# Recasting the first 25 microseconds of a fused transformer block: batch order, split weights, loads by batch, four dummy products

### What does this kernel compute?

```python
# x: 8 batches x 256 tokens x 256; c: 8 x 256; wmod: 256 x 1536
mod = (silu(c) @ wmod).reshape(8, 6, 1, 256)
sa, ca, ga, sb, cb, gb = (mod[:, i] for i in range(6))
ga, gb = (sign * maximum(abs, 0.25) of each)
h = layernorm(x) * (1 + ca) + sa
x = x + ga * attention(h)
h = layernorm(x) * (1 + cb) + sb
x = x + gb * ffn(h)           # 8 experts, two of them per token, and a shared one

def attention(h):
    Q, K, V = split(h @ c_attn_w + c_attn_b, 3)
    S = Q @ K.T * SCALE
    base = softmax(Q[:, :128] @ K[:, :128].T * SCALE)
    ctx = base @ V[:, :128]
    bias = tanh(ctx * gate) @ K[:, :128].T * (SCALE * layer_weight)
    return softmax(S + bias) @ V @ c_proj_w + c_proj_b
```

### What was edited?

The loads go by batch: batch 0, the first third of the modulation weight, batch 1, then the Q and K part of the weight by itself and the V part by itself. Statistics are taken for batch 0 and for batch 1 apart; batch 0 is normalised ahead of batch 1's statistics, and batches 2 and 3 are taken up behind batch 1's split. ScalarE runs a first exponential on a constant between its DMA issues, and the one of c ahead of the last three issues. The Q and K weight is split in two parts, one for each half of the products, and the first half is multiplied alone, ahead of batch 1's transposes. Four products of the identity with itself stand between batch 0's transposes and those products. The first scores of batch 0 move ahead of the weight fold. The three loads of the shared expert's last weight now count on the semaphore of the two before them.

```diff
 def sp_setup(sp):
+    qkv = w_qkv.rearrange("(k p) n -> p k n", p=P)
+    sp_first_x(sp, 0)
+    sp_mod(sp, 0, s_wmod0_in)
+    sp_first_x(sp, 1)
+    sp.dma_start(q3[:, :, 0:2 * D], qkv[:, :, 0:2 * D]).then_inc(s_wqkv_in, 16)
+    sp.dma_start(q3[:, :, 2 * D:], qkv[:, :, 2 * D:]).then_inc(s_wproj_in, 16)
+    sp.dma_start(p3, w_proj.rearrange("(k p) n -> p k n", p=P)).then_inc(s_wproj_in, 16)
+    for j in range(1, MCH):
+        sp_mod(sp, j, s_wmod_in)
...
 def act_setup(act):
     act.dma_start(cT[:], c_t.rearrange("(k p) b -> p k b", p=P)).then_inc(s_c_in, 16)
+    act.wait_ge(s_const, 1)
+    act.activation(lw[:, 5:6], minus_half[:, 0:1], ACT.Exp)
     act.dma_start(cols[:, 0:3 * KD], b_cols).then_inc(s_cols_in, 16)
     act.dma_start(cols[:, 3 * KD:3 * KD + 1], gate_col).then_inc(s_cols_in, 16)
+    act.wait_ge(s_c_in, 16)
+    act.activation(cS[:], cT[:], ACT.Exp, scale=-1.0).then_inc(s_c_exp, 1)
...
-    act.activation(wqk[0][:], q3[:, :, 0:2 * D], ACT.Copy).then_inc(s_whi, 1)
+    for m in range(KD):
+        act.activation(qk_part(wqk[0][:], m), qk_part(q3, m), ACT.Copy).then_inc(s_whi, 1)
...
+def qk_part(w, m):
+    return w[:, :, 0:2 * D].rearrange("p k (h m n) -> p k h m n", h=2, m=KD)[:, :, :, m, :]
...
+def pe_spin(pe, times):
+    for _ in range(times):
+        pe.matmul(HB[1][:, 0:P], ident[:], ident[:], start=True, stop=True)
...
 # scalar
     act_h(act, 0)
-    act_h(act, 1)
-    act_lw(act)
-    act_fold(act)
+    act_wcam(act)
     act.wait_ge(s_cols_ready, 3)
     act_qk(act, 0, 0)
+    act_lw(act)
+    act_h(act, 1)
+    act_fold(act)
     act_qk(act, 0, 1)
     act_kl(act, 0)
     act_fold_hi(act)
...
 # vector
+    dve_ln1_stats(dve, 0)
     dve_silu(dve)
-    dve_ln1_stats(dve, 0)
     dve_normalise(dve, 0)
+    dve_ln1_stats(dve, 1)
+    dve_sacol(dve)
+    dve_wqk(dve, 0)
+    dve_h(dve, 0)
+    dve_wqk(dve, 1)
+    dve_cols(dve)
     dve_normalise(dve, 1)
-    dve_wqk(dve)
-    dve_sacol(dve)
-    dve_cols(dve)
-    dve_h(dve, 0)
     dve_wcam(dve)
-    dve_ln1_stats(dve, 1)
     dve_h(dve, 1)
     dve_lw(dve)
+    dve_ln1_stats(dve, 2)
     dve_normalise(dve, 2)
     dve_normalise(dve, 3)
     dve_max(dve, 0, False)
...
 # tensor
     pe_modcol(pe)
     pe_xt(pe, 0)
+    pe_spin(pe, 4)
+    pe_qk(pe, 0, (0,))
     pe_xt(pe, 1)
     pe_fold_in(pe)
-    pe.wait_ge(s_wlo, 1)
-    pe_qk(pe, 0)
+    pe_qk(pe, 0, (1,))
+    pe_s1(pe, 0)
     pe_fold(pe)
-    pe_s1(pe, 0)
     pe_qk(pe, 1)
```

More of the change, by code:

```diff
@@ L189, in adaln_block @@
         s_wrt_in = sem("wrt_in")
-        s_wsd_in = sem("wsd_in")
+        s_xb1_in = sem("xb1_in")
         s_esum_done = sem("esum_done")
@@ L499, in pool_rstd2, with dve_stats @@
             pool_rstd(pool, s_var2, p + 1, mv2[:, :, 1], rs2[:], s_rstd2, 2 * p)
-        def dve_stats(dve, p, bst, mv, spare, stats, var, at):
-            for b, u in pair_of(p):
+        def dve_stats(dve, batches, nth, bst, mv, spare, stats, var, at):
+            for u, b in enumerate(batches):
                 for t in range(TT):
@@ L505, in dve_stats @@
             last.then_inc(stats, 1)
-            dve.wait_ge(stats, 2 * p + 1)
+            dve.wait_ge(stats, 2 * nth + 1)
             dve.memset(spare[:], 0.0).then_inc(stats, 1)
-            for j in range(at, at + 2 * TT):
+            for j in range(at, at + len(batches) * TT):
                 last = dve.bn_aggr(mv[:, j, :], bst[:, j, :])
@@ L514, in dve_ln2_stats @@
             dve.wait_ge(s_x1_ready, 2 * p + 2)
-            dve_stats(dve, p, bst2, mv2, spare2, s_stats2, s_var2, 0)
+            dve_stats(dve, (2 * p, 2 * p + 1), p, bst2, mv2, spare2, s_stats2, s_var2, 0)
         def dve_h2(dve, b):
@@ L814, in sp_setup, with sp_mod, sp_first_x @@
             def sp_setup(sp):
[L815 to L819, removed]
+                qkv = w_qkv.rearrange("(k p) n -> p k n", p=P)
[7 more added lines that the diff above has]
+                    sp_mod(sp, j, s_wmod_in)
+            def sp_mod(sp, j, into):
+                sp.dma_start(wmod_s[:, :, ms(j)], w_mod[:, ms(j)].rearrange("(k p) n -> p k n", p=P)).then_inc(into, 16)
+            def sp_first_x(sp, b):
+                sp.dma_start(res[:, b], x_in[b].rearrange("(t p) d -> p t d", p=P)).then_inc((s_x0_in, s_xb1_in)[b], 16)
             def sp_x(sp, first, after, into):
@@ L830, in sp_later @@
                 for j, (f, m) in enumerate(FT):
-                    sp.dma_start(d3[0:m, j, :], sh_down_t[f:f + m, :]).then_inc(s_wsd_in, 16)
+                    sp.dma_start(d3[0:m, j, :], sh_down_t[f:f + m, :]).then_inc(s_wrt_in, 16)
             def sp_modrow(sp):
@@ L884, in act_setup, with act_wcam @@
                 act.dma_start(bprow[:], b_proj.partition_broadcast(B)).then_inc(s_cols_in, 16)
-                act.wait_ge(s_c_in, 16)
-                act.activation(cS[:], cT[:], ACT.Exp, scale=-1.0).then_inc(s_c_exp, 1)
                 act.wait_ge(s_wqkv_in, 16)
-                act.activation(wqk[0][:], q3[:, :, 0:2 * D], ACT.Copy).then_inc(s_whi, 1)
+                for m in range(KD):
+                    act.activation(qk_part(wqk[0][:], m), qk_part(q3, m), ACT.Copy).then_inc(s_whi, 1)
+            def qk_part(w, m):
+                return w[:, :, 0:2 * D].rearrange("p k (h m n) -> p k h m n", h=2, m=KD)[:, :, :, m, :]
+            def act_wcam(act):
+                act.wait_ge(s_wproj_in, 32)
                 act.activation(wv[0][:, :, 0:P], q3[:, :, 2 * D:2 * D + P], ACT.Copy).then_inc(s_whi, 1)
@@ L905, in act_later @@
             def act_later(act):
-                act.wait_ge(s_wrt_in, 32)
+                act.wait_ge(s_wrt_in, 32 + 16 * len(FT))
                 for name, dst in later:
@@ L910, in act_later_down @@
             def act_later_down(act):
-                act.wait_ge(s_wsd_in, 16 * len(FT))
+                act.wait_ge(s_wrt_in, 32 + 16 * len(FT))
                 for j, (f, m) in enumerate(FT):
@@ L929, in dve_sacol, with dve_wqk @@
                 dve.tensor_scalar(sacol[:, KD:2 * KD, :], mt[:, KD:2 * KD, :], 1.0, None, ALU.add).then_inc(s_sacol_ready, 1)
-            def dve_wqk(dve):
-                dve.wait_ge(s_whi, 1)
-                dve.tensor_tensor(wqk[1][:], q3[:, :, 0:2 * D], wqk[0][:].bitcast(F32), ALU.subtract).then_inc(s_wlo, 1)
+            def dve_wqk(dve, m):
+                dve.wait_ge(s_whi, 1 + m)
+                dve.tensor_tensor(qk_part(wqk[1][:], m), qk_part(q3, m), qk_part(wqk[0][:], m).bitcast(F32), ALU.subtract).then_inc(s_wlo, 1)
             def dve_wcam(dve):
-                dve.wait_ge(s_whi, 2)
+                dve.wait_ge(s_whi, KD + 1)
                 dve.tensor_tensor(wv[1][:, :, 0:P], q3[:, :, 2 * D:2 * D + P], wv[0][:, :, 0:P].bitcast(F32),
@@ L940, in dve_fold_lo @@
             def dve_fold_lo(dve):
-                dve.wait_ge(s_whi, 3)
+                dve.wait_ge(s_whi, KD + 2)
                 dve.tensor_tensor(wv[1][:, :, P:P + D], bank(TR[1]), wv[0][:, :, P:P + D].bitcast(F32), ALU.subtract).then_inc(s_wlo, 1)
@@ L1030, in pe_fold_in @@
             def pe_fold_in(pe):
-                pe.wait_ge(s_wqkv_in, 16)
+                pe.wait_ge(s_wproj_in, 32)
                 for j in range(KD):
@@ L1041, in pe_fold @@
                 pe.wait_ge(s_wvt_ready, 1)
-                pe.wait_ge(s_wproj_in, 16)
+                pe.wait_ge(s_wproj_in, 32)
                 for m in range(KD):
@@ L1063, in pe_xt, with pe_qk @@
                 last.then_inc(s_xt_done, 1)
-            def pe_qk(pe, b):
+            def pe_qk(pe, b, ms=(0, 1)):
                 u = b % 2
@@ L1071, in pe_qk @@
                     pe.wait_ge(s_qk_second, b)
-                for m, to in enumerate(QK):
+                for m in ms:
+                    to = QK[m]
+                    pe.wait_ge(s_wlo, 1 + m)
                     for half in range(2):
@@ L1083, in pe_v @@
                 else:
-                    pe.wait_ge(s_wlo, 3)
+                    pe.wait_ge(s_wlo, KD + 2)
                     pe.wait_ge(s_qk_first, b + 2)
@@ L1241, in dve_x1, with dve_ln1_stats, pool_rstd1 @@
                 last.then_inc(s_y_ready, 1)
[L1243 to L1249, removed]
+            LN1 = ((0,), (1,), (2, 3), (4, 5), (6, 7))
+            def dve_ln1_stats(dve, n):
+                dve.wait_ge(*((s_x0_in, 16), (s_xb1_in, 16), (s_x1p_in, 16), (s_x2p_in, 32), (s_x2p_in, 32))[n])
+                dve_stats(dve, LN1[n], n, bst1, mv1, spare1, s_stats1, s_var1, LN1[n][0] * TT)
+            def pool_rstd1(pool, nth, first, last):
+                at = slice(LN1[first][0] * TT, (LN1[last][-1] + 1) * TT)
+                pool_rstd(pool, s_var1, last + 1, mv1[:, at, 1], rs1[:, at], s_rstd1, 2 * nth)
             def dve_normalise(dve, b):
-                dve.wait_ge(s_rstd1, 2 * min(b // 2, 2) + 2)
+                dve.wait_ge(s_rstd1, 2 * (0, 1, 2, 2, 3, 3, 3, 3)[b] + 2)
                 if b >= 2:
@@ L1324, in act_weights @@
                     act.wait_ge(s_wlo_later, 2 + NF)
-                    act.wait_ge(s_wlo, 3)
```

(11 more changed lines are left out.)

### Where does the old version spend its time?

One profiled execution on the slowest core, in us unless ns is written; L12 is line 12 of the kernel. 1 busy time (PEld: TensorE's weight loads), 2 busy tenths in 40 slices (PEclk: granted clock), 3 DMA queues, 4 the chain that ended last, 5 costly groups with the idle time before them and its releaser, 6 DMA issues.

```text
span 280.3 us, 6226 instructions
## 1 busy us (share of the span) xinstructions
PE 255.0 (91%) x1797; PEld 235.2 (84%) x1797; DVE 203.1 (72%) x632; ACT 161.3 (58%) x429; POOL 131.8 (47%) x148
## 2 busy tenths in 40 slices
PE   0899999898999999999999869999999999999970
PEld 0797687897889999897989668989999999999960
DVE  1675875048998764586479758376899978989986
ACT  2438568868566763937536456355666666666630
POOL 4120303754153048776893574510455645555650
PEclk9999999999999999999999999999999999999995
DMA  6895006343334102243152122624753467475644
GB/s 230 282 340 153 0 15 219 85 122 122 90 62 121 40 16 94 85 122 94 57 170 86 40 96 97 207 80 124 198 155 119 131 174 255 142 250 204 219 135 173
DMA packets 30352, 37.90 MB, mean 135 GB/s; under 512 B 4604, under 2 KB 24935, under 8 KB 30320
## 3 DMA queue, kind: packets, MB, share of 16 engines
q1 hardware_dynamic: 25824, 28.63, 34.3%
q0 software_dynamic: 3216, 8.46, 8.0%
q10 hardware_dynamic: 1280, 0.41, 0.6%
HBM read 25.18 MB, written 12.71 MB: 135 GB/s over the span
## 4 chain that ended last, share of the span: by engine, by line
PE 70%; DVE 8%; issue 7%; ACT 5%; DMA 4%; POOL 3%; ACTq 1%; SPq 1%; DVEq 0%; POOLq 0%
PE bank L347 15%; PE bank L349 14%; PE bank L348 14%; PE bank L1146 4%; PE bank L1118 3%; PE bank L1365 2%; PE bank L1138 2%; PE bank L1101 2%; PE bank L1129 2%; PE bank L1110 2%; DMA mh<-routed_out 2%; PE bank L1019 1%; DMA routed_out<-yo_all,dest 1%; PE bank L1395 1%; PE bank L1396 1%
## 5 line engine op out<-in xcount | busy, mean ns | idle before, releaser
L1494 POOL DMA_INDIRECT routed_out<-yo_all,dest x35 | 38.5, 1101 | 44.0 <-issue 22.4
L710 POOL DMA_INDIRECT routed_in<-h2all,slot_u x32 | 31.5, 984 | 23.6 <-DVE slot_u L691 13.4
L347 PE MATMUL bank<-experts_w,h2T_lo 128*128 x117 | 39.7, 339 | 0.0
L349 PE MATMUL bank<-experts_w,h2T_hi 128*128 x117 | 36.2, 309 | 0.0
L348 PE MATMUL bank<-experts_w,h2T_hi 128*128 x117 | 36.0, 308 | 0.0
L347 PE MATMUL bank<-h2T_hi,wsgu_lo 128*128 128x256 f32 (+1 forms) x96 | 27.9, 291 | 2.5 <-issue 2.5
L349 PE MATMUL bank<-h2T_hi,wsgu_hi 128*128 128x256 f32 (+1 forms) x96 | 27.0, 281 | 0.0
L348 PE MATMUL bank<-h2T_lo,wsgu_hi 128*128 128x256 f32 (+1 forms) x96 | 26.9, 281 | 0.0
L1420 ACT ACTIVATE wstage<-bank 128x176 f32<-128x176 f32 x39 | 12.4, 317 | 22.2 <-PE bank L349 22.2
L347 PEld LDWEIGHTS bank<-experts_w,h2T_lo 128*128 128x128 f32 x117 | 22.2, 190 | 0.6 <-issue 0.4
L348 PEld LDWEIGHTS bank<-experts_w,h2T_hi 128*128 128x128 f32 x117 | 22.3, 190 | 0.0
(11 more groups left out here) (278 smaller groups left out, 825.1 us busy)
## 6 DMA issues: line engine op xcount, KB each, us to landing
h2all<-routed_in SPq DMA_DIRECT2D x39, 130.0 KB
wstage<-gu_t SPq DMA_DIRECT2D x8, 352.0 KB, 3.1
res<-x SPq DMA_DIRECT2D x4, 512.0 KB, 9.1
mx<-modrow SPq DMA_DIRECT2D x8, 256.0 KB, 3.7
mh<-modrow SPq DMA_DIRECT2D x8, 256.0 KB
exchange<-routed_out SPq DMA_DIRECT2D x8, 256.0 KB
wmod_s<-w_mod SPq DMA_DIRECT2D x3, 512.0 KB, 9.8
out<-res SPq DMA_DIRECT2D x6, 256.0 KB
```

The lines of the kernel that those rows point to most:

```text
L347: pe.matmul(out_ap, l[1], r[0], start=start, stop=False)
L349: return pe.matmul(out_ap, l[0], r[0], start=False, stop=stop)
L710: pool.indirect_dma_start(out=routed_in, out_offset=bass.IndirectOffsetOnAxis(slot_u[:, i, j:j + 1], 0), in_=h2all[:, j % (2 * NB), :], in ...
L1494: pool.indirect_dma_start(out=routed_out, out_offset=bass.IndirectOffsetOnAxis(dest[:, t % 16:t % 16 + 1], 0), in_=yo[t % 6], in_offset=No ...
```

### How long did it take before?

| What | Value |
|---|---|
| median of 3 runs | 282.86 us |
| profiled execution: its own time, its span | 282.21 us, 280.3 us |
| TensorE busy over the span | 255.0 us (91%), 1797 matmuls |
| VectorE, ScalarE, GpSimd busy | 203.1 us (72%), 161.3 us (58%), 131.8 us (47%) |
| TensorE busy in 12 to 16, 16 to 20, 20 to 24 us | 2.55, 4.00, 4.00 us |
| matmuls in those stretches | 13, 23, 29 |
| granted TensorE clock in those stretches | 1.00 in each |
| DMA rate in 4 to 8, 12 to 16, 24 to 28 us | 318, 374, 26 GB/s |

### What was expected?

TensorE, busy 91% of the span, was taken to bound the kernel. The 2.3 us gained at the start were all to be lost again, ending at +0.6; it predicted 283.3 us, likely between 281.6 and 285.2.

### What happened to the run time?

About level: a run takes 0.45% more time than it did.

| Kernel | Median | Ratio to the kernel before | 95% interval |
|---|---|---|---|
| before | 282.94 us (280.99 to 286.57, 41 runs) | | |
| changed | 284.23 us (282.07 to 286.88, 41 runs) | 1.0045 | 1.0028 to 1.0062 |

The change makes the kernel slower by 0.45%, about 1.3 us: a small loss, but clear of the scatter.

The account below looks back on a forecast made before the run.

Parts of the forecast that it names:

- the opening counts by how early it is fed: TensorE, busy 91% of the span, hardly waits from 14.53 us; an earlier feed counts unless a later wait gives it back.
- The first products start near 12.2 us: Opening, Q and K: half the weight split (0.6), batch 1's normalisation (0.7), earlier exponential and smaller load (about 1) gain 2.3 us.
- About 1.3 us of transposes: TensorE: batch 1's and the fold's transposes now follow the first products, so the second batch's products begin about 1 us earlier.
- The maximum moves to about 23.4: VectorE: batches 2 and 3 wait for batch 1's split (17.9 us), moving batch 0's row maximum from 22.03 to about 23.4.
- the slack is 0.7: Before, ScalarE's last copy of batch 1's Q and K ended at 25.88 us and TensorE took it up at 26.61.
- its own sum: Whole kernel: 2.3 us gained at the start, all of it lost again, and +0.6 us at the end.
- The strongest way to over 1% slower: Second half's 12 products stay slow, the late maximum costs fully and a second wait follows: about 286 us; over 1% slower 10%.
- the late maximum at its full price: Part of the slower case: batch 0's late row maximum costs its full 1.4 us.
- a second wait as long: Part of the slower case: another wait as long as the late maximum's full 1.4 us.

Follow-up runs that it names:

- the first four experiments: Changed kernel, statistics early: 0.9992; kernel before, statistics late: 1.0030; changed kernel, batch 1 loaded behind the Q and K weight: 1.0052; changed kernel without the four dummies: 1.0034.

### Why was the prediction right?

**The main cause.** The changed order makes the first row maximum of batch 0 late: in VectorE's list it stands behind the statistics and the normalisation of batches 2 and 3, and these now stand behind batch 1's split. That split is late because batch 1 is transposed behind the first half of batch 0's products (TensorE) and scaled behind the copies of that half (ScalarE). TensorE comes back to batch 1's first scores and waits for the copies that follow that maximum. With the maximum alone moved ahead of the normalisation of batches 2 and 3, the kernel took 0.9968 (0.9936 to 1.0001) of the time before; with the statistics alone moved ahead of batch 1's split, 0.9992 (0.9964 to 1.0021); as changed, 1.0045 (1.0028 to 1.0062). Each of the two moves in one list takes the loss away, as far as these intervals tell.

**"TensorE bounds the kernel, so the opening counts by how early it is fed and by what is given back."** Right. The two profiled traces stay 2.2 us apart from batch 1's first scores (26.61 and 28.80 us) to the last batches' second scores (129.3 and 131.5).

**"The first products start near 12.2 us, 2.3 us earlier."** About right: five profiled runs of kernels one or two small edits away from the changed one started them at 12.42 to 12.93 us, against 14.53 before. The changed kernel's own profiled execution started them at 13.91, as ScalarE could take up its weight only at 10.61 us instead of 8.05 to 8.93.

**"About 1.3 us of transposes come behind that start, so that batch 1's products begin about 1 us earlier."** The size was off. The transposes held TensorE from 16.64 to 18.20, 1.56 us, at the slow pace. In the run without the dummies, with the weight early, batch 1's products began at 21.04 in place of 21.64 us: 0.6 us earlier, not 1. Half of the missing 0.4 us is the start (2.1 us earlier there, not 2.3), and half are the transposes, 1.56 us there too in place of 1.3.

**"The maximum moves to about 23.4, the copies to 27.2, the slack is 0.7, so TensorE continues 0.6 us later."** This was the step that decided, and it held. Without the dummies the maximum came at 23.43, and batch 1's first scores 0.71 us later than before. That the first number is met to 0.03 us is luck, as two errors in it cancel. The prediction had the statistics of batches 2 and 3 start from about 18.4 us; they started at 18.91, 0.5 later. And it took 3.77 us from there to the normalisation, as before; it took 3.22, as GpSimd's reciprocal root between them lasted 1.01 us in place of 1.46. In the changed kernel's own profile the maximum came at 24.91 and the scores 2.19 us later than before: both are 1.48 us more than without the dummies, and so is the start of its first products, from the late weight.

That the gain is swallowed, and not only reduced, shows in three runs that had the maximum in this place: the changed kernel, the one without the dummies, and the one with batch 1 loaded behind the Q and K weight. TensorE's waits ahead of the scores were 0.97, 1.25 and 1.95 us, longer the sooner TensorE got there, and the scores started 11.04, 11.05 and 11.05 us after ScalarE had taken up batch 1's scaling (17.76, 16.27 and 16.26 us). From that scaling on, the lists of VectorE, GpSimd and ScalarE set the moment in these three runs. The distance from the first products is 14.89 us in all three, but that is partly a coincidence: in two of them its first 3.85 us are the slow products of the first half and their copies, and in the third they are batch 1's statistics and normalisation on VectorE. With the maximum moved, the distance from the scaling was 9.98 us and that from the first products 13.82.

The Trainium skill says in "PSUM — Partial Sum Buffer", under "Engine vs sequencer instructions", that the queues of ScalarE, VectorE and GpSimdE are strict FIFO. The trace agrees: VectorE idled 3.08 us in front of batch 1's split, from 15.7 to 18.8 us, though the data of batches 2 and 3, next in its list behind the split but for four small steps, had landed near 17.6.

**The size of the whole.** The prediction was +0.4 us on the median (283.3 against 282.86), though its own sum gave +0.6; the measurement is +1.3 us (284.23 against 282.94). The direction and the mechanism held; the size is a third to a half of what was measured, and the rest stays open. Two things that the sum left out bear on it. The first is late landings: the execution in which the weight was taken up 2.5 us later than in the run without the dummies (10.61 against 8.15) had batch 1's scores 1.5 us later (28.80 against 27.32), and how often that happens was not measured. The second is the fall of the clock near 170 us, worth 1.9 us where it was read. Among the changed kernel's timed executions 12 of 43 had a mean granted clock of 0.984 or less and took 284.91 us on average; the 9 at 0.993 or more took 283.49. Of the kernel before, executions timed beside the first four experiments have their clocks on record: 3 of 35 had such a low clock and took 285.1 to 286.0 us, and the 13 at 0.993 or more took 282.88 on average. At a high clock the two kernels are thus 0.6 us apart, as the sum had it. They were not timed side by side, so this is a hint: whether the change makes the fall more frequent is not shown.

**The strongest way to over 1% slower,** the second half's products at the slow pace, the late maximum at its full price and a second wait as long, came about in part and did not reach 286. In the changed kernel's profile the first six of those twelve products were slow (2.19 us for all twelve, 1.51 to 1.58 us where all were fast), and the maximum was 2.9 us late. A second wait did not follow: from these scores up to 135 us TensorE's waits are those of the kernel before, 0.9, 0.7, 0.6 and 0.2 us.

**What did not show an effect.** The four dummy products: without them 1.0034 (1.0001 to 1.0067), inside the changed kernel's own interval. VectorE's order by itself: the kernel before, with the statistics of batches 2 and 3 behind batch 1's split, took 1.0030 (0.9993 to 1.0067) and showed no new wait, since its batch 1 was transposed early and the statistics moved only from 15.62 to 16.31 us. That interval leaves room for a loss of up to 0.67%, so the run does not rule one out; it says that statistics behind the split become late only where the split itself is late.

### What carries over to other kernels?

An earlier start of the bounding engine is worth only what survives the first later wait. Before you trust such a gain, follow each helper engine's list one round further and see which short operation that others wait for now stands behind work that became late. When the waits of the bounding engine differ from run to run (0.97, 1.25, 1.95 us) and the distance from some earlier operation of another engine to the end of the wait does not (11.04 to 11.05 us), the lists of the other engines own that stretch, and the cure is a move in one of them. Look for the operation from which the distance is constant, and check on the chain that the runs went the same way: two equal distances can also be made of different parts.

### What did the runs show of the hardware?

The first Q and K products run at two paces, 0.21 and 0.12 us from one to the next, and the moment of the change is not set by the list of work. For 256 columns, 0.213 us is 1.2 columns a nanosecond, the lower level of TensorE's clock, although the granted clock reads 1.00 in all these windows. In the kernel before the pace changed near 18.5 us, in the changed one near 19.6, without the dummies near 17.5. In two runs, the kernel before with its statistics late and the changed one with batch 1 loaded late, the products were fast from the first one on. The rows of the run without the dummies, then those of the run with batch 1 loaded late:

```profile
12.81 0.41 PE L348 MATMUL bank<-hT_lo,wqk_hi 128*128 128x256 f32 x1
13.02 0.41 PE L349 MATMUL bank<-hT_hi,wqk_hi 128*128 128x256 f32 x1
```

```profile
12.64 0.28 PE L348 MATMUL bank<-hT_lo,wqk_hi 128*128 128x256 f32 x1
12.76 0.27 PE L349 MATMUL bank<-hT_hi,wqk_hi 128*128 128x256 f32 x1
```

What it is worth: the kernel before took 7.11 us from its first products to batch 1's (14.53 to 21.64), and with the same list of TensorE but the fast pace throughout 5.35 us (14.62 to 19.97), a difference of 1.76 us between two executions. That is more than the whole effect of the change, so the ends of single traces say little about it. The Trainium skill, in "TensorE: Matmul & The Clock Gate" under "What's actually happening", says that how much runs at the slow clock differs from one run of the same kernel to the next. No kernel was profiled twice here; these two traces, of kernels with the same list of TensorE, agree with it.

Loads issued alike land at different times: the Q and K weight's part, issued near 2.3 us in the same place of the queue, was taken up by ScalarE at 8.15, 8.26, 8.38, 8.93 and 10.61 us in five kernels with the same loads.
